# A graph stack's third layer: three passes over the edges replaced by one pass with a running segment softmax

**Profile.** One profiled execution on the slowest core, in us unless ns is written; L12 is line 12 of the kernel. 1 busy time (PEld: TensorE's weight loads), 2 busy tenths in 40 slices (PEclk: granted clock), 3 DMA queues, 4 the chain that ended last, 5 costly groups with the idle time before them and its releaser, 6 DMA issues.

```text
span 3249.6 us, 46116 instructions
## 1 busy us (share of the span) xinstructions
PE 1928.7 (59%) x9566; PEld 1696.5 (52%) x9567; DVE 1669.9 (51%) x4775; ACT 933.6 (29%) x2677; POOL 1859.9 (57%) x1913
## 2 busy tenths in 40 slices
PE   4454445468778773557777777736666634444452
PEld 3343334467777772227777777725555233333352
DVE  5664444446666677644444444475556533333335
ACT  2222222344434421112222222249982100000012
POOL 7777774377777720027777777535440077777730
PEclk7675555655555556777777777768888855555566
DMA  3121111333333311185556666525550422221100
GB/s 84 52 55 52 52 52 32 88 104 104 103 103 104 104 33 28 69 193 106 106 106 107 105 105 104 102 60 127 125 130 0 168 52 53 52 52 52 53 22 20
DMA packets 245210, 261.77 MB, mean 81 GB/s; under 512 B 36482, under 2 KB 197937, under 8 KB 245108
## 3 DMA queue, kind: packets, MB, share of 16 engines
q1 hardware_dynamic: 180260, 114.16, 15.7%
q0 software_dynamic: 56448, 116.57, 15.5%
q10 hardware_dynamic: 8400, 29.95, 2.9%
HBM read 194.89 MB, written 65.66 MB: 80 GB/s over the span
## 4 chain that ended last, share of the span: by engine, by line
POOL 22%; issue 13%; DVE 12%; PE 11%; DVEq 3%; DMA 3%; ACT 1%; SPq 0%; ACTq 0%; POOLq 0%
POOL gathered L624 12%; POOL gathered L605 8%; PE PS L985 5%; DVE wide L1461 4%; DMA gathered<-table,ix 2%; POOL pool_rows L637 2%; DVEq L406 1%; PE PS L1223 1%; DVEq L1461 1%; PE PS L1217 1%; PE PS L1201 1%; PE PS L977 1%; DVE gathered L1900 1%; DMA tableB<-pool_rows 1%; PE PS L1211 1%
## 5 line engine op out<-in xcount | busy, mean ns | idle before, releaser
L955 PE MATMUL PS<-gathered,oneh 128*128 x1792 | 446.9, 428 | 558.6 <-SPq L491 220.9
L605 POOL DMA_INDIRECT gathered<-table,ix x516 | 491.1, 952 | 428.7 <-issue 419.2
L955 PEld LDWEIGHTS PS<-gathered,oneh 128*128 128x128 f32 x1792 | 384.8, 317 | 622.2 <-issue 622.1
L624 POOL DMA_INDIRECT gathered<-table,src_tiles x416 | 394.9, 949 | 295.0 <-SPq L465 168.5
L637 POOL DMA_INDIRECT pool_rows<-table,item_i x416 | 423.3, 1018 | 207.8 <-issue 125.3
L624 POOL DMA_INDIRECT gathered<-in_x_dram,item_i x416 | 397.7, 956 | 132.3 <-issue 125.6
L1461 DVE TENSOR_TENSOR pool_rows<-pool_rows,PS 128x128 f32 x448 | 128.5, 287 | 330.9 <-PE PS L955 282.9
L1161 PE MATMUL PS<-gathered,oneh 128*128 128x136 f32 x896 | 242.1, 451 | 68.0 <-issue 34.8
L1161 PEld LDWEIGHTS PS<-gathered,oneh 128*128 128x128 f32 x896 | 207.9, 330 | 84.3 <-DVE gathered L1725 46.8
L690 ACT ACTIVATE gathered<-gathered,tT 128x128 f32<-128x128 f32 x416 | 132.8, 390 | 391.9 <-DMA gathered<-in_x_dram,item_i 391.9
L651 POOL TENSOR_TENSOR gathered<-gathered,pool_rows 128x516 f32<-128x516 f32 x132 | 138.5, 1051 | 172.7 <-PE PS L944 124.7
(11 more groups left out here) (376 smaller groups left out, 3256.1 us busy)
## 6 DMA issues: line engine op xcount, KB each, us to landing
spill<-gathered SPq DMA_DIRECT2D x132, 258.0 KB, 6.7
gathered<-spill SPq DMA_DIRECT2D x132, 258.0 KB, 3.1
gathered<-rel_rows ACTq DMA_DIRECT2D x56, 512.0 KB, 3.8
table<-wide SPq DMA_DIRECT2D x26, 512.0 KB, 2.6
gathered<-table,ix POOLq DMA_INDIRECT x516, 2.5
gathered<-in_x_dram,item_i POOLq DMA_INDIRECT x416, 2.5
pool_rows<-table,item_i POOLq DMA_INDIRECT x416, 2.6
table<-pool_rows SPq DMA_DIRECT2D x26, 256.0 KB, 3.0
```

The lines of the kernel that those rows point to most:

```text
L605: pool.indirect_dma_start(ring[:, b, k, 0:width], None, table, bass.IndirectOffsetOnAxis(ap=ix[:, b, k:k + 1], axis=0)).then_inc(s_rows[b] ...
L624: pool.indirect_dma_start(slots[:, q % RT, :], None, table, bass.IndirectOffsetOnAxis(ap=index[:, q:q + 1], axis=0)).then_inc(s_tile[q // ...
L955: mm = pe.matmul(sums_in(b, k, D), oneh[:, b, k, :], slots_flat[:, bass.ds(at[k] * D, D)], start=True, stop=True)
```

**Timings so far.**

| what | us |
|---|---|
| time, median of 3 runs | 3249.73 |
| the profiled execution, its own time | 3251.36 |
| its span in the trace | 3249.6 |
| PE busy (TensorE matmul) | 1928.7 |
| DVE busy (VectorE) | 1669.9 |
| ACT busy (ScalarE) | 933.6 |
| POOL busy (GpSimd) | 1859.9 |

**Task.**

```python
src, tgt = (edge_index[0], edge_index[1])
rel_in = jnp.concatenate([node_features[src], node_features[tgt]], axis=1)
h = jnp.zeros_like(node_features)
for r in range(R):
    mask = edge_type == r
    rel_t = _lrelu(rel_in @ W_R[r] + b_R[r])
    Q = rel_t @ W_Q[r] + b_Q[r]
    K = rel_t @ W_K[r] + b_K[r]
    V = rel_t @ W_V[r] + b_V[r]
    e = _lrelu(jnp.concatenate([Q, K], axis=1) @ a_w + a_b)[:, 0]
    e_m = jnp.where(mask, e, -1e+30)
    seg_max = jax.ops.segment_max(e_m, tgt, num_segments=num_nodes)
    seg_max = jnp.where(seg_max > -1e+29, seg_max, 0.0)
    ex = jnp.where(mask, jnp.exp(e - seg_max[tgt]), 0.0)
    denom = jax.ops.segment_sum(ex, tgt, num_segments=num_nodes)
    attn = ex / jnp.maximum(denom[tgt], 1e-16)
    h = h + jax.ops.segment_sum(V * attn[:, None], tgt, num_segments=num_nodes)
return jax.nn.elu(h)
```

**Modification.** Layer 2 gets the form of layer 1: one pass over 129 groups of four items, with turns of 32 items for the running maxima. A step of the pass does, for one group, the gathers, the joining of rows and the scores; for the group 13 steps back it builds one-hots that hold the edges' weights and scatters; VectorE then adds the sums of the group 14 steps back. The store of the joined rows to DRAM, their way back, GpSimd's weighting, the stage of maxima and both ways of making one-hots go. The joined rows stay in SBUF (16 groups). The turned one-hots are made by ScalarE from a table of edge targets that is broadcast from DRAM (512 KB for each two groups), and the target's node block is loaded from DRAM for each item (64 KB, on the SyncE queue) rather than kept in SBUF. In the setup beside layer 0, TensorE spreads one more list over the items and turns one more table.

TensorE, of the pass (scores, maxima and factors of the turns as in layer 1, left out):

```diff
+                    def node_parts(g):
+                        pe.wait_ge(s_hot, 2 * (NG4 + g) + 2)
+                        pe.wait_ge(s_blk[g % 3], (g // 3 + 1) * 16 * G)
+                        if g >= 2:
+                            pe.wait_ge(s_zadd, g - 1)
                         for k in range(G):
-                            mm = pe.transpose(four(2 * b)[:, k, :], oneh[:, b, k, :], ident[:, :])
+                            mm = pe.matmul(four(2 + g % 2)[:, k, :], onehT[:, g % SL, k, :], blocks[:, g % 3, k, :], start=True, stop=True)
+                        mm.then_inc(s_z, 1)
...
+                    def turn_relation_rows(g):
+                        pe.wait_ge(s_rel, g + 1)
+                        if g >= 2:
+                            pe.wait_ge(s_relTc, g - 1)
+                        for k in range(G):
+                            mm = pe.transpose(four(4 + g % 2)[:, k, :], rel5[:, g % LAG2, k, 0:D], ident[:, :])
+                        mm.then_inc(s_relT, 1)
...
+                    def scatter_relations(g):
+                        pe.wait_ge(s_oh5, g + 1)
+                        pe.wait_ge(s_acc, ACC0 + 2 * NI + G * g)
+                        for k in range(G):
+                            mm = pe.matmul(relation_sums(k), oneh[:, g % SL, k, :], rel5[:, g % LAG2, k, :], start=True, stop=True)
+                        mm.then_inc(s_scat5, 1)
...
+                    for step in range(G5 + LAG):
+                        c, k = divmod(step - CH // G, CH // G)
+                        if 0 <= c < NCH2 and k < len(pieces) and pieces[k]:
+                            pieces[k](NCH + c)
+                        if step + 1 < G5:
+                            node_parts(step + 1)
+                        if step < G5:
+                            turn_relation_rows(step)
+                        if step >= LAG:
+                            scatter_relations(step - LAG)
+                        if step < G5:
+                            relation_scores(step)
```

VectorE, of the pass:

```diff
+                    def add_relations(g):
+                        u = node_tiles(mybir.EngineType.DVE, tab2, g * G, NV2)
+                        if g % (CH // G) == 0:
+                            rescale_relations(NCH + g * G // CH, u[0])
+                        dve.wait_ge(s_scat5, g + 1)
+                        for k in range(G):
+                            a = acc2[:, bass.ds(u[k], 1), :].rearrange("p o d -> p (o d)")
+                            dve.wait_ge(s_acc, ACC0 + 2 * NI + g * G + k)
+                            dve.tensor_tensor(a, a, relation_sums(k), ALU.add).then_inc(s_acc, 1)
+
+                    def relation_rows(g):
+                        dve.wait_ge(s_z, g + 1)
+                        dve.wait_ge(s_rows[g % SL], (g // SL + 1) * 16 * G)
+                        if g >= LAG2:
+                            dve.wait_ge(s_scat5, g - LAG2 + 1)
+                        rows_ = rel5[:, g % LAG2, :, 0:D]
+                        dve.tensor_tensor(rows_, four(2 + g % 2), ring5[:, g % SL, :, :], ALU.add).then_inc(s_zadd, 1)
+                        dve.wait_ge(s_zadd, g + 1)
+                        dve.scalar_tensor_tensor(rows_, rows_, 0.2, rows_, ALU.mult, ALU.max).then_inc(s_rel, 1)
+
+                    def weighted_onehots(g):
+                        c = NCH + g * G // CH
+                        if g >= SL:
+                            dve.wait_ge(s_scat5, g - SL + 1)
+                        for k in range(G):
+                            i = g * G + k
+                            ins = dve.tensor_scalar(oneh[:, g % SL, k, :], iota[:, 0:P], tab2["rel"][:, i:i + 1], weight5[:, c % 2, i % CH:i % CH + 1],
+                                                    ALU.is_equal, ALU.mult)
+                        ins.then_inc(s_oh5, 1)
...
+                    visits = (clamp_relations, scan_rows_alone, scan_over_rows, scan_rows_joined, relation_exponents, edge_weights)
+                    for step in range(G5 + LAG + 1):
+                        c, k = divmod(step - CH // G, CH // G)
+                        if 0 <= c < NCH2 and k < len(visits):
+                            visits[k](NCH + c)
+                        if step > LAG:
+                            add_relations(step - LAG - 1)
+                        if step < G5:
+                            relation_rows(step)
+                        if 0 <= step - LAG < G5:
+                            weighted_onehots(step - LAG)
```

SyncE and GpSimd:

```diff
-                        fetch = {4: (0, 8), 8: (8, 16), 11: (16, 22)}
-                        if turn in fetch:
-                            fetch_node_parts(*fetch[turn])
                     tiles_down(NJ)
                     sp.sem_inc(s_table, 1)
-                    fetch_node_parts(22, NJ)
-                    spill("A2", lambda b, it, last: (s_relu[b], it + 1), ring2, D + 1, spill2)
-                    for b in range(SL):
-                        sp.wait_ge(s_scored[b], 1 + past("A2"))
-                    unspill("B2", ring, D + 1, spill2)
+                    node_blocks = tableB.rearrange("n (r d) -> (n r) d", d=D).rearrange("(u p) d -> u p d", p=P)
+                    for g in range(G5):
+                        u = node_tiles(mybir.EngineType.SP, tab2, g * G, NV2)
+                        if g >= 3:
+                            sp.wait_ge(s_z, g - 2)
+                        for k in range(G):
+                            sp.dma_start(blocks[:, g % 3, k, :], node_blocks[bass.ds(u[k], 1), :, :].rearrange("o p d -> (o p) d")).then_inc(s_blk[g % 3], 16)
...
-                    gather_loop("A2", (), table2, D, 2)
-                    for b in range(SL):
-                        pool.wait_ge(s_scored[b], 1 + past("A2"))
-                    pool.memset(wide_flat, 0.0)
...
+                    for g in range(G5):
+                        if g >= SL:
+                            pool.wait_ge(s_zadd, g - SL + 1)
+                        for k in range(G):
+                            i = g * G + k
+                            pool.indirect_dma_start(
+                                ring5[:, g % SL, k, :], None, table2,
+                                bass.IndirectOffsetOnAxis(ap=tab2["src4"][:, i:i + 1], axis=0)).then_inc(s_rows[g % SL], 16)
```

ScalarE, of the pass:

```diff
+                    def turned_relations(g):
+                        act.wait_ge(s_relb[g // 2 % 2], (NG4 // 4 + g // 4) * 16 + 16)
+                        if g >= SL:
+                            act.wait_ge(s_z, g - SL + 1)
+                        hot = onehT[:, g % SL, :, :].rearrange("p g n -> p (g n)")
+                        act.activation(hot, relb[:, g // 2 % 2, g % 2 * G * P:(g % 2 + 1) * G * P], ACT.Square, bias=minus_p[:, 0:1]).then_inc(s_hot, 1)
+                        act.wait_ge(s_hot, 2 * (NG4 + g) + 1)
+                        act.activation(hot, hot, ACT.Relu, scale=-1.0, bias=ones_col[:, 0:1]).then_inc(s_hot, 1)
+                        if g % 2 == 1 and 2 * (g // 2 + 2) < G5:
+                            broadcast_relations(g // 2 + 2)
```

More of the change, by code:

```diff
@@ L45, in gnn_stack @@
     SL = 4
+    CH = 32
     K1, NI = 4, 448
[L47 to L53, removed]
+    Q1 = NI // K1
+    G5 = -(-(4 * Q + NV2 - 1) // G)
+    NCH2 = -(-G5 * G // CH)
+    NI2 = NCH2 * CH
+    assert NI >= 4 * Q + NV - 1 and NI % (SL * G) == 0 and Q1 <= P
+    turns = {p: NI // (SL * G) for p in ("A0", "B1", "A3")}
+    IT = turns["A0"]
     H, C = t["L1_gnn_att_src"].shape
@@ L157, in gnn_stack @@
         items_g = score_w[0:1, 0:NI]
[L158 to L179, removed]
+        rel_items = region[0:NI2 // 8, ROW:ROW + 8 * P]
+        LAG2 = 16
+        R1W = D + 1
+        rel5 = pool_rows[:, 0:LAG2 * G * R1W].rearrange("p (s g f) -> p s g f", s=LAG2, g=G)
+        ring5 = pool_rows[:, LAG2 * G * R1W:LAG2 * G * R1W + SL * G * D].rearrange("p (b g d) -> p b g d", b=SL, g=G)
+        blocks = pool_rows[:, LAG2 * G * R1W + SL * G * D:LAG2 * G * R1W + SL * G * D + 3 * G * D].rearrange("p (b g d) -> p b g d", b=3, g=G)
         RW = SL * G * (W1C + H)
@@ L214, in gnn_stack @@
         any_reset = score_w[:, smalls + H + 3:smalls + H + 4]
-        pick_item = score_w[:, smalls + 8:smalls + 8 + CH]
+        expo5, masked5 = (score_w[:, of_late + n * P:of_late + (n + 1) * P] for n in range(2))
+        weight5 = score_w[:, of_late + 2 * P:of_late + 2 * P + 2 * CH].rearrange("p (n i) -> p n i", n=2)
         reset1, fwd, rev = stg_flat[:, 0:P + 1], stg_flat[:, 132:132 + P], stg_flat[:, 264:264 + P + 1]
@@ L262, in gnn_stack @@
         GIVEN = {n: m + 1 for m, n in enumerate(("src cast", "dst cast", "counts 0", "reached 0", "within 0", "tables", "weights", "shift taken",
-                                                 "delta 0", "items 0 taken", "counts 1", "within 1", "half 0 taken", "half 1 taken", "src8", "rel rows"))}
+                                                 "delta 0", "items 0 taken", "counts 1", "within 1", "half 0 taken", "half 1 taken", "src8", "masked 1", "rel rows", "rel rows 1", "boundary nodes"))}
```

(165 more changed lines are left out.)

329 lines of the change are left out of this document (76 added, 253 removed).

**Estimate beforehand.** The prediction took the pass as bound by a VectorE-TensorE loop: 826 + 55 + 15 us, about 895 against about 1,000, saving 105; tables save perhaps 15, setup gives a few back. Forecast 3120 us, range 3010 to 3235.

**After the run.** The kernel now needs 4.1% less time.

The changed kernel takes 3119.52 us (median of 4 runs, 3115.26 to 3122.94) against 3249.76 us before (4 runs). The ratio is 0.9593, 95% interval 0.9573 to 0.9613: 130 us less.

A forecast was written before the change was run, and what follows sets the result against it.

The forecast's parts named there:

- gathers would no longer be the limit: In the pass: gathers alone set a floor of about 129 x 5.0 = 645 us, and steps would be longer.
- a round: Each step of the pass closes a loop between VectorE and TensorE: about 5.4 us at full clock, 7.2 at half.
- The round's list: Per step of the pass: four additions 1.65 us, joining rows 1.45 us, turning, and scatter about 1.1 us at full clock.
- turning was taken as nearly as long as the scatter: On TensorE, per step: turning the rows takes a little less than the scatter's about 1.1 us at full clock.
- The scans: In each step, the part not fitting into the wait for the scatter adds, with register loads, some 0.5 us.
- All 129 steps: The steps of the pass, at 6.4 us each, make 826 us.
- The last 13 groups: At the end of the pass, the last 13 steps without gathers take some 55 us.
- the start: The start of the pass takes 15 us.
- the clock of A2 (0.74): TensorE in the pass: as many matmuls for a group as in A2, so 6.4 us a step was taken.
- The strongest way to the other side: TensorE stays at clock 0.50: 8.2 us a step, pass 1,140 us, kernel about 3370 us; chance of slower 0.13.
- 105 us for the pass: Three stages in series with the start, about 1,000 us, become one pass of about 895 us, saving about 105 us.
- The tables' term: The tables before the pass, no longer interrupted by loads of node parts, save perhaps 15 us.

**Why the prediction was right, and which of its terms were off.**

**The main cause of the 130 us.** Two stages that stood alone behind the gathers, the maxima (56 us) and pass B2 (280 us), have left the path, and the one pass that took over their work costs 210 us more than the first of the three stages (A2, the gathers and scores) did: 880 us from its first gather to the stage behind it, against 670 us for A2 and 1009 us for all three. That is 128 us; 14 us come from the tables before the pass and 6 us are lost behind it. The prediction put its gain there, and there the traces show it.

**What sets the length of a step.** The prediction said that gathers would no longer be the limit (5.0 us for four), and that a step would be a round: four additions, joining, turning, scatter, and again additions, as there is one set of PSUM banks (TensorE's output memory) for the sums. It forecast 6.4 us, and the 115 steps that have the whole round take 6.36 us in the mean. Three runs bear on it. With the scatter ahead of the turning on TensorE and the one-hots ahead of the additions on VectorE, the same work takes 3043.3 us in place of 3119.5 us and the additions' wait for the scatter falls from 91.1 to 20.8 us. With VectorE's part of that alone it takes 3063.7 us and the wait is 54.8 us. With half the gathers left out, the steps stay at 6.42 us, so the gathers are not their bound. TensorE's work is not all of it either, as the same matmuls end sooner in another order. The granted clock did rise with that, from 0.71 to 0.76 with VectorE's part and to 0.77 with both, and part of the gain is the clock's. At about the same clock the order still counts: a turn of eight steps takes 50.2 to 52.0 us at 0.70 in the change, and 48.9 to 49.8 us at 0.71 with VectorE's part. In the stretches at 1.00 TensorE is busy for 210 of 307 us, and there its work is not the limit. In those at 0.50 it is busy for 393 of 425 us, and there the round and TensorE's own work come to nearly the same, which no run here tells apart.

**Terms that were off, and cancelled.** The round's list left out the weighted one-hots, four of them 1.11 us on VectorE, between the joined rows and the scatter: moving them alone took 56 us off the kernel, 38 of them in the steps and 13 at the end of the pass, so they were a link. Against this, turning was taken as nearly as long as the scatter; it is about half of it, 1.12 us where the scatter takes 2.09 us at clock 0.50, and 0.66 us where it takes 1.16 us at clock 1.00. The round was said to take 5.4 us at full clock and 7.2 us at half; ordinary steps wholly at one level take 5.3 to 5.8 us at full clock (one took 6.2 us) and 6.2 to 6.5 us at half. At full clock the scatter waits for the one-hots, behind which the turning is hidden, so the two errors cancel; at half clock turning is 1 us shorter than was thought, and the clock is worth about half of the 1.8 us that it was given. The scans were given 0.5 us a step together with the register loads: the step that begins a turn, where VectorE waits for the last scores, is 2.6 us longer than the others once in eight, 0.32 us in the mean.

**The ends of the pass.** All 129 steps were counted alike, 826 us; the first 13 have no scatter and run at the gathers' 5.30 us, so the steps take 801 us from the first joining to the last. The last 13 groups were given 55 us and take 70 us; the start was given 15 us and takes 6 us; 3 us lie between the last addition and the stage behind. The pass was to take 895 us and takes 880 us.

**TensorE's clock.** The prediction took the clock of A2 (0.74) for the pass, as a group has as many matmuls; the records have 28 instructions for a group against 24 in A2, as four turnings gave way to four scatters. The granted clock is 0.71 in the pass, a mean over stretches at 0.50 and at 1.00 that take turns; no run here shows what decides between them. The strongest way to the other side was that TensorE would stay at 0.50, as in layer 1's pass, with 8.2 us a step and 3370 us in all. In the trace, ordinary steps wholly at 0.50 take 6.2 to 6.5 us and those that begin a turn 9.3 us, some 6.7 us in the mean (an estimate from these steps), so that way was priced too high as well. In the last 13 steps, where TensorE is busy for 36 of 69 us, the clock is 0.50 throughout. The Trainium skill (TensorE: Matmul & The Clock Gate, Part 1) says that "the default state is throttled, and activity releases the throttle". The drop in the last steps agrees; layer 1's pass before, at 0.50 with TensorE busy for 353.7 of 440 us, doesn't show it.

**The sum as written.** Its terms were 105 us for the pass, 15 us for the tables and a few back for the setup, which makes about 3130 us rather than the 3120 us that it named. The tables' term held: from the first product of the tables to the first gather it was 86.1 us and is 70.2 us, 16 us less, of which the setup took 2 us back. The pass brought 23 us more than its term, partly because the three stages took 1009 us and not 1000, and 6 us were lost behind the pass, unforeseen; 4 of them lie in layer 3's 416 gathers, which take 960 ns each where they took 949 ns, and why isn't shown. That 3120 us was met so closely is luck in part: it is owed to these cancelling, not to each term.

**What to carry to other kernels.**

When two passes become one software pipeline, count the round through the engines, not each engine's busy time: over the main part of the pass TensorE was busy for 82% of the time and VectorE for 67%, and yet the steps were no shorter than the chain from one addition to the next. In such a round the order of independent work inside each engine's program decides: what the other engine waits for goes first, and that added no work here and gave 76 us on top of the 130 us of the change itself. Where the clock moves as well, compare steps at the same granted clock before an order gets the credit. Price the first and last steps of the pipeline by themselves, since the first lack the round and the last lack everything but it.

**What the runs showed of the hardware.**

Four additions of 290 ns each take 1.59 us in the new pass, where each waits for the one before on its semaphore, and 0.95 us in layer 1's pass before, where two accumulators alternate so that each waits for the one before the last:

```profile
904.90 0.95 DVE L1749 TENSOR_TENSOR wide<-wide,PS 128x136 f32 x4
```

That is 0.6 us a group, though these additions have 136 columns and those of the new pass 129. The Trainium skill (VectorE: DVE Perf Modes, The DRAIN you can't avoid) says of a chain of copies that a semaphore after each costs nothing extra. Both passes have a semaphore after each addition, so the traces don't test that; they differ in which addition is waited for.

Turning four tiles of 32-bit numbers against the identity stands in the records as four instructions of TensorE, while four products of about the same size stand as eight. At granted clock 0.50 the turning takes 1.12 us and the four products of the scatter 2.09 us; at 1.00 they take 0.66 and 1.16 us.
